# Wide part of blocks 1 to 3: three of its 19 one-hot chunks summed by VectorE instead of TensorE

## What was changed

In blocks 1 to 3 TensorE sums only the first 16 of the 19 chunks in the wide bank. VectorE then adds the other three: for each it multiplies the one-hot chunk by its f32 weights (one for each partition, `look_w[:, c]`) and adds, the first time to the PSUM bank, the next two times to `wide_deep_look`, each step waiting for the one before. The result of the first step goes to `wide_deep_look`, so ScalarE's copy of the bank is left out. VectorE's steps stand ahead of the one-hot builds for the block after next, of `sum_deep` and of `turned_lo(b + 1, 1)`. Block 0 stays as it was. What TensorE counts as work for the gathers falls with the number of chunks.

```diff
+COLUMN_GROUPS = P // WCOLS
+FULL = NCH - NCH % COLUMN_GROUPS
+def act_ops(use):
+    return 0 if use[0] == "wide" and use[1] > 0 else ACT_OPS[use[0]] * halves(use)
+def dve_ops(use):
+    return 1 if use[0] == "wide" and use[1] > 0 else DVE_OPS[use[0]] * halves(use)
...
 def act_count(k):
-    return sum(ACT_OPS[use[0]] * halves(use) for use in IO_ORDER[:k + 1])
+    return sum(act_ops(use) for use in IO_ORDER[:k + 1])
 def dve_count(k):
-    return sum(DVE_OPS[use[0]] * halves(use) for use in IO_ORDER[:k + 1])
+    return sum(dve_ops(use) for use in IO_ORDER[:k + 1])
...
-            def wide_looked(b):
-                act.wait_ge(io_full, IO_AT["wide", b, 0] + 1)
-                if b >= 2:
-
-                    act.wait_ge(io_full, IO_AT["sum", b - 2, 0] + 1)
-                nc.scalar.copy(wide_deep_look[b % 2][:], io_bank(("wide", b, 0))[:]).then_inc(io_act, 1)
...
-            wide_looked(0)
+            act.wait_ge(io_full, IO_AT["wide", 0, 0] + 1)
+            nc.scalar.copy(wide_deep_look[0][:], io_bank(("wide", 0, 0))[:]).then_inc(io_act, 1)
...
                     turned_hi(b + 1, 0)
-                    wide_looked(b + 1)
                     turned_hi(b + 1, 1)
...
+            def wide_rest(b):
+
+                use = ("wide", b, 0)
+                dve.wait_ge(io_full, IO_AT[use] + 1)
+                dve.wait_ge(onehot_ready, (b + 1) * NCH)
+                if b >= 2:
+
+                    dve.wait_ge(io_full, IO_AT["sum", b - 2, 0] + 1)
+                total = wide_deep_look[b % 2]
+                for c in range(FULL, NCH):
+                    ins = nc.vector.scalar_tensor_tensor(out=total[:], in0=onehot[:, c, :].bitcast(f32),
+                                                         scalar=look_w[:, c:c + 1],
+                                                         in1=io_bank(use)[:] if c == FULL else total[:],
+                                                         op0=ALU.mult, op1=ALU.add)
+                    if c == FULL:
+                        ins.then_inc(io_dve, 1)
+                        dve.wait_ge(io_dve, dve_count(IO_AT[use]))
+                    else:
+                        step(ins)
+
             def weigh_first(b):
                 if b == 0:
                     dve.wait_ge(w3_loaded, 16)
-                dve.wait_ge(io_act, act_count(IO_AT["wide", b, 0]))
+                    dve.wait_ge(io_act, act_count(IO_AT["wide", 0, 0]))
...
                     take_tiles(b + 1, 1)
+                    wide_rest(b + 1)
                 if b + 2 < BLOCKS:
                     build_onehot(b + 2, 0)
...
-                use, groups = ("wide", b, 0), P // WCOLS
+                use, groups, chunks = ("wide", b, 0), COLUMN_GROUPS, NCH if b == 0 else FULL
...
-                for c in range(NCH):
+                for c in range(chunks):
...
-                                            start=c < groups, stop=c >= NCH - groups)
+                                            start=c < groups, stop=c >= chunks - groups)
```

## The program it belongs to

```python
wide = dense @ Wd_wide
for si, wi in zip(S, w):
    wide = wide + wi[si]
wide = wide + wc0[S[3] * VOCABS[4] + S[4]]
wide = wide + wc1[S[5] * VOCABS[6] + S[6]]
deep_in = jnp.concatenate([dense @ Wd_deep] + [Ei[si] for Ei, si in zip(E, S)], axis=1)
h = jax.nn.relu(deep_in @ W1)
h = jax.nn.relu(h @ W2)
deep = h @ W3
return bias + deep + wide        # VOCABS = [125000, 25000, 12500, 375, 375, 1000, 500, 100]
```

## Where the time went without the edit

| | |
|---|---|
| time, median of three runs | 119.67 us (119.65 to 119.74) |
| the profiled execution: its own time, its span | 119.41 us, 117.6 us |
| TensorE busy | 113.9 us (97% of the span), 595 matmuls |
| VectorE busy | 77.2 us (66%), 195 instructions |
| ScalarE busy | 57.8 us (49%), 106 instructions |
| GpSimd busy | 80.8 us (69%), 92 instructions |
| share of TensorE in the chain that ended last | 88%, of it the wide look-up (L854) 4% |

### Its profile

One profiled execution on the slowest core, in us unless ns is written; L12 is line 12 of the kernel. 1 busy time (PEld: TensorE's weight loads), 2 busy tenths in 40 slices (PEclk: granted clock), 3 DMA queues, 4 the chain that ended last, 5 costly groups with the idle time before them and its releaser, 6 DMA issues.

```text
span 117.6 us, 1749 instructions
## 1 busy us (share of the span) xinstructions
PE 113.9 (97%) x595; PEld 89.0 (76%) x595; DVE 77.2 (66%) x195; ACT 57.8 (49%) x106; POOL 80.8 (69%) x92
## 2 busy tenths in 40 slices
PE   5999999999999999999999999999999999999992
PEld 2757665877887886888888886788888888688892
DVE  3799999948999944929994504847997004534450
ACT  5799977169593251238255052407628052406230
POOL 7578888575787773667777768377777766377630
PEclk9999999999999999999999999999999999999999
DMA  2897954459732343033334442120000000000000
GB/s 72 244 213 268 232 149 85 82 149 279 271 25 20 21 85 27 5 27 25 28 23 71 36 26 23 11 21 3 0 9 0 0 0 0 0 0 0 6 0 3
DMA packets 6073, 7.47 MB, mean 64 GB/s; under 512 B 2748, under 2 KB 3772, under 8 KB 6064
## 3 DMA queue, kind: packets, MB, share of 16 engines
q0 software_dynamic: 2336, 1.61, 17.2%
q1 hardware_dynamic: 3728, 5.74, 14.9%
HBM read 7.32 MB, written 0.03 MB: 62 GB/s over the span
## 4 chain that ended last, share of the span: by engine, by line
PE 88%; DVE 5%; ACT 2%; DMA 2%; issue 0%
PE l_ps L901 18%; PE l_ps L903 18%; PE l_ps L902 18%; PE io_ps L842 12%; PE io_ps L893 6%; PE io_ps L854 4%; DVE onehot L569 3%; PE l_ps L958 3%; PE io_ps L866 2%; PE l_ps L826 2%; DMA idx_raw<-in_index_dram 2%; PE io_ps L983 1%; ACT xt_lo L430 1%; ACT xt_hi L429 1%; PE io_ps L997 1%; PE io_ps L1013 1%
## 5 line engine op out<-in xcount | busy, mean ns | idle before, releaser
L388 POOL DMA_INDIRECT x_pair<-in_rows_dram,idx_gather x32 | 33.5, 1048 | 13.3 <-issue 5.1
L569 DVE TENSOR_SCALAR onehot<-idx_bc,row_id 128x512 fp32r<-128x512 f16 x76 | 33.0, 496 | 2.3 <-PE io_ps L854 2.1
L401 POOL DMA_INDIRECT cross<-in_wc_dram,idx_cross x25 | 24.8, 990 | 10.3 <-issue 4.9
L901 PE MATMUL l_ps<-xt_hi,w_hi 128*128 128x512 f32 x60 | 23.9, 398 | 0.0
L903 PE MATMUL l_ps<-xt_hi,w_lo 128*128 128x512 f32 x60 | 23.6, 393 | 0.0
L902 PE MATMUL l_ps<-xt_lo,w_hi 128*128 128x512 f32 x60 | 23.5, 391 | 0.0
L388 POOL DMA_INDIRECT x_two<-in_rows_dram,idx_gather x16 | 17.6, 1097 | 7.7 <-issue 3.7
L842 PE MATMUL io_ps<-onehot,table_hl 128*128 128x512 f32 x76 | 21.4, 405 | 0.2 <-DVE onehot L569 0.2
L429 ACT CAST xt_hi<-io_ps 64x512 fp32r<-64x512 f32 x20 | 11.6, 579 | 16.2 <-PE io_ps L842 16.0
L842 PEld LDWEIGHTS io_ps<-onehot,table_hl 128*128 128x128 f32 x76 | 14.2, 189 | 5.1 <-issue 1.3
L459 ACT ACTIVATE h<-l_ps 128x512 f32<-128x512 f32 (+2 forms) x10 | 5.0, 512 | 21.5 <-PE l_ps L903 21.5
(11 more groups left out here) (101 smaller groups left out, 140.7 us busy)
## 6 DMA issues: line engine op xcount, KB each, us to landing
idx_bc<-idx_dram SPq DMA_DIRECT2D x3, 640.0 KB, 7.2
w_sb<-in_w_dram SPq DMA_DIRECT2D x4, 256.0 KB, 4.6
dense_x<-in_dense_x_dram SPq DMA_DIRECT2D x4, 154.0 KB
table<-in_wc_rows_dram SPq DMA_DIRECT2D x1, 564.0 KB, 3.8
x_pair<-in_rows_dram,idx_gather POOLq DMA_INDIRECT x32, 3.5
w_sb<-in_w_dram SPq DMA_DIRECT2D x1, 512.0 KB, 4.3
cross<-in_wc_dram,idx_cross POOLq DMA_INDIRECT x25, 2.4
table<-in_small_dram SPq DMA_DIRECT2D x1, 256.0 KB, 3.5
```

The source lines that it names most:

```text
L388: nc.gpsimd.indirect_dma_start(out=x_two[:, t // 2, t % 2 * ROW:(t % 2 + 1) * ROW] if f == 2 else x_pair[:, t, f * ROW:(f + 1) * ROW], out ...
L401: nc.gpsimd.indirect_dma_start(out=cross[:, c, t:t + 1], out_offset=None, in_=wc[c], in_offset=bass.IndirectOffsetOnAxis(ap=idx_cross[:, c ...
L569: nc.vector.tensor_scalar(onehot[:, CHUNK0[i] + c, :], idx_bc[:, b % (BLOCKS - 1), i, :], row_id[:, c:c + 1], None, ALU.is_equal).then_inc ...
L901: count(nc.tensor.matmul(dst, w_hi, a_hi, start=start, stop=False), columns, free=True)
```

## Timing with the edit

Change in run time: -0.33%.

The changed kernel takes 119.27 us (median), against 119.66 us of the kernel before in the same runs: a ratio of 0.9967 with a 95% interval of 0.9954 to 0.998. That is 0.39 us less, in the stated range and in the direction forecast, but little more than half of the 0.70 us forecast. The single times spread wider than before: 118.74 to 119.76 us.

What follows compares the result with a forecast made beforehand. TensorE, 97% busy, was taken to bound the kernel; 0.23 us saved per block, 0.70 us over blocks 1 to 3, and no new wait gave 119.67 - 0.70 = 118.97 us, range 118.75 to 119.35 us.

Steps and rivals of the forecast that it cites:

- What bounds the kernel and what the change saves: TensorE, 97% busy, sets the end; three matmuls fewer in each wide look-up of blocks 1 to 3 save 0.70 us.
- count by the matmul: Block 3's wide look-up as 19 matmuls at 65 ns on TensorE: three fewer save 0.20 us.
- count by the round of four: Block 3's wide look-up as five rounds of four quarters at 0.25 us: a whole round less saves 0.25 us.
- The added work on VectorE: Three dependent steps after the wide look-up, 2.3 to 2.4 us, fit before TensorE needs the turned values in block 3.
- six one-hot builds: In blocks 1 and 2, builds of 0.5 us each mixed into VectorE's added work, which still fits, closely.
- the missing copy on ScalarE: Some 0.6 us leaves ScalarE in each of three blocks, worth nothing by itself.
- No new wait: Gathers released a little later cost nothing: VectorE was through with all but the last addition 0.92 us before TensorE.

## Review

### Why the prediction was right in direction and 0.3 us too far

**What bounds the kernel and what the change saves: right, a little too large.** The prediction said that TensorE sets the time and that three wide matmuls fewer save 0.23 us in each of three blocks, some 0.70 us. The wide look-up went from 1.24, 1.25 and 1.24 us to 1.02, 1.03 and 1.04 us, which is 0.64 us in all: 0.20 to 0.22 us each, nearer to the prediction's count by the matmul (0.20 us) than to its count by the round of four (0.25 us). From the start of block 0's wide look-up to TensorE's last group of matmuls it is 95.80 us before and 95.09 us after, 0.71 us less.

**The added work on VectorE: right.** The prediction gave the three steps 2.3 to 2.4 us, so that the turned low part would come half a microsecond before TensorE needs it in block 3. The steps ran from 100.97 to 103.30 us, 2.33 us, and the low part came 0.42 us ahead. For blocks 1 and 2 it put six one-hot builds ahead of the low part and called the fit close; in the trace three stand ahead of it, and it comes 1.7 us before TensorE's first product that may need it. With two of the three steps left out the kernel took 119.39 us, no less than the 119.27 us of the changed kernel. That the missing copy on ScalarE brings nothing was forecast; no run tests it by itself.

**"No new wait": wrong, and this is the step that failed.** The prediction saw that the gathers are released a little later against TensorE's work, and dismissed it because VectorE had been through with all but the last addition 0.92 us before TensorE. That margin was read from one gather that landed 2.45 us after its issue. In the changed kernel the last gather landed 3.26 us after its issue, VectorE waited 1.5 us for it, and the last addition started 0.80 us after the start of TensorE's last group instead of 0.62 us. That is a loss of 0.18 us in the one execution that was profiled; the changed kernel with the left-out matmuls still counted as work for the gathers lost 0.26 us in this way, and the one with a single added step on VectorE 0.37 us. By the medians it is some 0.2 us: the change alone is worth 0.39 us, and 0.6 us where the wait is gone. Another 0.06 us of the shortfall is the amount by which the saving on TensorE was set too high.

**The cause of the late landing is a collision with an instruction fetch.** TensorE releases the gathers as its counted work goes on. With the left-out matmuls counted as before, so that the last gather was issued exactly as far ahead of TensorE's last group as before (3.13 us), the kernel took 119.33 us and the gather landed 3.7 us after its issue. What had moved is a packet of 16 KB with which instructions are fetched: against the start of block 0's wide look-up it started at 92.07 us before the change and at 93.36 us after it. There it takes 1.12 us, until 113.75 us, just when the last gather's packets come; one pair of them starts only at 113.73 us, 0.22 us after the end of the burst that the others form. By the Trainium skill's page DMA: Bandwidth & Descriptors (Queues, rings and completion order) an engine drains a whole packet before it turns to the next queue; the trace agrees with that to 0.02 us, though its records don't name the engine. The last of the gather's 16 completions then comes at 114.83 us, 1.08 us after the end of the instruction packet, 0.95 us after the other 15. In seven of the eight traces one completion of a gather stands 1.08 us behind the end of this packet; in the eighth no gather was under way. So the packet's end, and not the gather's issue, sets this landing. The kernel before met the packet too, but with its second-last gather, for which nothing waited; the change put the last one in its place. Why the completion takes 1.08 us more, no run shows.

Two runs took the last gather out of the packet's way, each in its own way. With the last 16 gathers issued one step earlier the changed kernel took 119.12 us, a ratio of 0.9954, and the kernel before with the same edit 1.0004. With nine matmuls more in TensorE's filler at the start, and nearly the same columns, the packet started at 91.26 us, the last gather landed after 2.46 us, and the ratio was 0.9953, while the kernel before with the same edit stood at 1.0002. In both pairs the change is worth 0.6 us, near TensorE's full saving.

**The start isn't it.** In the profiled execution block 0's wide look-up began 0.16 us later than in the profile of before. But over the eight traces it began anywhere from 19.10 to 19.91 us, in kernels whose block 0 differs at most in the cut fillers, and the 19.26 us of the changed kernel occurs in a trace of the kernel before (with the last gathers earlier) too. Absolute times of two traces of this kernel mustn't be compared without that offset.

**What stays open.** What fixes the place of the instruction packet isn't settled. Nine fewer TensorE matmuls came with a later packet and nine more in the filler with an earlier one, but the same nine in the kernel before moved it 0.24 us later. Only the packet's place and its effect on the gather are shown. Each kernel has one trace, and the intervals of the ratios with the wait (0.9964 to 0.9967) and without it (0.9953 and 0.9954) overlap; that the other executions lose time in the same way is inferred from the medians.

### What to carry to other kernels

When a saving on the bounding engine comes out smaller than its own timeline shows, look at the last join of the kernel: who waited last before and who after, and how far ahead the second-latest arrival was. A margin that rests on one DMA's latency should be set against the longest landing in the trace, not the typical one: here 2.4 us was usual, 3.3 us occurred already in the trace before, behind another instruction packet of 16 KB, and 0.9 us of slack was just that difference. An edit that changes the number of instructions can come with a shift of the instruction fetches, so leave the last small transfers room for such a meeting; here an issue 1.0 us earlier (110.57 instead of 111.57 us) was enough.

### What the runs showed of the hardware

An instruction fetch isn't free when it meets a small transfer on which the end hangs. The 16 KB packets took 0.88 to 1.59 us in these traces, and a gather of 128 single elements, usually landed in 2.4 us, had its last completion 1.08 us after the end of such a packet; where that was the last gather of the changed kernel, it landed 3.3 to 3.7 us after its issue. The Trainium skill's page Runtime: NRT & Kernel Launch (Instruction fetch mechanics) calls the cost of such a refill mostly hidden; in the kernel before it was hidden, and in the three traces of the changed kernel and its variants where it met the last gather it cost 0.18 to 0.37 us at the end.
